# Input layer's matmuls split over two halves of the rows, in three trips instead of nine units

**Trace summary.** The page is one execution under the profiler, slowest core; times in us unless marked ns, Lnnn a source line. Parts: engine busy times, 40 slices in busy tenths (PEclk is TensorE's granted clock), DMA queues, the critical chain, the costliest instruction groups (busy, mean ns, idle before and its releaser), DMA issues.

```text
span 1851.7 us, 39602 instructions
## 1 busy us (share of the span) xinstructions
PE 1728.8 (93%) x14208; PEld 1445.6 (78%) x14208; DVE 1230.9 (66%) x2833; ACT 872.3 (47%) x1954; POOL 620.5 (34%) x683
## 2 busy tenths in 40 slices
PE   0499999999999999999999999999999999999996
PEld 0497887878788787878878788887878878788865
DVE  7858577584856748476684857658485775848563
ACT  2215536264453626445363544626355362644554
POOL 2324334142433414243241423424143341424121
PEclk9999999999999999999999999999999999999979
DMA  7122233323223332322333232233422333223222
GB/s 135 18 52 55 56 66 84 65 70 70 68 59 69 76 75 66 71 63 61 65 83 79 59 69 61 72 66 76 86 55 56 69 80 65 71 46 73 57 68 68
DMA packets 219803, 125.29 MB, mean 68 GB/s; under 512 B 118744, under 2 KB 217432, under 8 KB 217432
## 3 DMA queue, kind: packets, MB, share of 16 engines
q1 hardware_dynamic: 219608, 122.76, 30.5%
HBM read 23.59 MB, written 18.87 MB: 23 GB/s over the span
## 4 chain that ended last, share of the span: by engine, by line
PE 43%; issue 24%; POOL 16%; DVE 11%; ACT 4%; DMA 1%; POOLq 1%; SPq 0%; DVEq 0%; ACTq 0%
PE conv_ps L827 18%; POOL yg L426 9%; PE dw_ps L915 8%; PE inv_ps L850 6%; POOL x_lo L410 3%; PE two_ps L840 3%; DVE patches L707 3%; PE two_ps L890 2%; DVE st L621 2%; PE two_ps L877 2%; PE inv_ps L900 2%; PE inv_ps L877 1%; POOL xt L401 1%; ACT yg L495 1%; ACT z L490 1%
## 5 line engine op out<-in xcount | busy, mean ns | idle before, releaser
L827 PE MATMUL conv_ps<-x_hi,taps_lo 128*128 128x288 f32 x1728 | 568.0, 329 | 0.0
L827 PE MATMUL conv_ps<-x_hi,taps_hi 128*128 128x288 f32 x1728 | 534.6, 309 | 21.1 <-DVE taps_lo L785 21.1
L827 PE MATMUL conv_ps<-x_lo,taps_hi 128*128 128x288 f32 x1728 | 539.1, 312 | 0.0
L426 POOL TENSOR_TENSOR yg<-yg,fft_col 80x576 f32<-80x576 f32 x256 | 292.6, 1143 | 442.2 <-ACT yg L495 441.9
L490 ACT ACTIVATE z<-inv_ps 64x288 f32<-64x288 f32 (+2 forms) x768 | 302.2, 393 | 162.4 <-PE inv_ps L900 146.5
L727 DVE COPY z<-inv_ps 64x288 f32<-64x288 f32 (+2 forms) x768 | 331.2, 431 | 70.2 <-PE inv_ps L900 53.9
L827 PEld LDWEIGHTS conv_ps<-x_hi,taps_hi 128*128 128x128 f32 x1728 | 328.0, 190 | 54.0 <-issue 27.2
L827 PEld LDWEIGHTS conv_ps<-x_hi,taps_lo 128*128 128x128 f32 x1728 | 327.7, 190 | 30.2 <-issue 24.2
L827 PEld LDWEIGHTS conv_ps<-x_lo,taps_hi 128*128 128x128 f32 x1728 | 327.8, 190 | 24.6 <-issue 23.8
L410 POOL TENSOR_TENSOR x_lo<-xt,x_hi 128x288 fp32r<-128x288 f32 x192 | 153.2, 798 | 459.2 <-ACT x_hi L461 459.2
L717 DVE TENSOR_TENSOR yg<-two_ps,fft_col 80x288 f32<-80x288 f32 x512 | 208.8, 448 | 141.5 <-PE two_ps L890 140.3
(11 more groups left out here) (107 smaller groups left out, 1783.8 us busy)
## 6 DMA issues: line engine op xcount, KB each, us to landing
zside<-z SPq DMA_DIRECT2D x768, 78.0 KB, 2.8
x<-in_x_dram SPq DMA_DIRECT2D x64, 288.0 KB, 5.9
xb<-x SPq DMA_DIRECT2D x256, 72.0 KB, 2.1
out_dram<-xb SPq DMA_DIRECT2D x64, 288.0 KB, 4.3
dw<-in_dw_taps_dram SPq DMA_DIRECT2D x4, 1024.0 KB, 15.0
wout<-in_w_out_dram SPq DMA_DIRECT2D x8, 4.0 KB, 1.9
zside<-in_c_grid_dram SPq DMA_DIRECT2D x1, 121.5 KB, 2.1
xb<-in_l_weight_dram SPq DMA_DIRECT2D x4, 12.0 KB, 1.6
```

Source lines behind the costliest of these rows:

```text
L426: pool.tensor_tensor(spectrum[0:NFR, m % YRING], spectrum[0:NFR, m % YRING], fft2_col[0:NFR, GC * m:GC * (m + 1)].unsqueeze(2).broadcast_t ...
L827: done = mm(conv_ps[a % CONV_BANKS][:, 0:CN], taps[:, j, dx, :], data[:, j, :, dx:dx + W], start=(i == 0), stop=(i == MACS - 1))
```

**Starting point.**

| | us |
|---|---|
| median of 3 runs | 1856.41 (1856.40 to 1858.66) |
| profiled execution: its own time | 1853.89 |
| its span in the trace | 1851.7 |
| TensorE busy | 1728.8 (93%) |
| VectorE busy | 1230.9 (66%) |
| ScalarE busy | 872.3 (47%) |
| GpSimd busy | 620.5 (34%) |
| mean granted TensorE clock | 0.993 |

**Task.**

```python
x = x + L0_conv(gn(x))            # 9x9, 32 -> 32
x = x + L1_conv(gn(x))
# L1_conv:
x = conv1x1(x, w_in) + b_in       # the input layer, 32 -> 64
f = rfft2(patches 8x8 of x) * fft1
y = gelu(concat(f.real, f.imag))
x = irfft2(complex(y) * fft2)
x = gelu(depthwise7x7(x) + b_dw)
x = conv1x1(x, w_out) + b_out
```

**Patch.** The input layer's table keeps only two columns for the band (`q % 2`), since rows 0 to 63 hold bands 0 and 1 and rows 64 to 127 hold bands 2 and 3. Each position is now two matmuls, one on each half of the rows, with 64 x 2 = 128 moving columns, into two different PSUM banks. Six positions (a row of patches) make a trip, in two thirds of three positions; a trip fills 384 columns of four banks and runs in one step. The three trips run in steps 10, 13 and 16. VectorE copies four banks of 384 columns for each trip. The convolution's shares of steps 10 to 17 rise from 3 to 8, which makes those of all other steps smaller, since the sum of matmuls is fixed.

```diff
-WIN_STEP, DFT_STEP, IDFT_STEP, DW_STEP = 9, 18, 20, 25
+WIN_TRIPS = (10, 13, 16)
+WIN_POS = PAIRS // 2
+DFT_STEP, IDFT_STEP, DW_STEP = 18, 20, 25
...
-CONV_WEIGHT = [20 if n == 0 else 3 if n < DFT_STEP else 16 if n < IDFT_STEP else 14 if n < DW_STEP
+CONV_WEIGHT = [20 if n == 0 else 3 if n < 10 else 8 if n < DFT_STEP else 16 if n < IDFT_STEP else 14 if n < DW_STEP
                else 10 if n < DFT_STEP + GROUPS else 12 if n < IDFT_STEP + GROUPS else 9 for n in range(STEPS)]
...
-        win = sb("win", [P, C2, BANDS])
+        win = sb("win", [P, C2, 2])
...
-        NWIN = BR * PAIRS // 2
+        NWIN = 4 * len(WIN_TRIPS)
...
-        def win_units(n):
-
-            return range(n - WIN_STEP, n - WIN_STEP + 1) if 0 <= n - WIN_STEP < NWIN else range(0)
+        def win_trips(n):
+
+            return [r for r, step in enumerate(WIN_TRIPS) if step == n]
...
-                nc.scalar.activation(win[C * q:C * q + C, :, q], win_in[C * q:C * q + C, :], ACT.Copy).then_inc(win_laid, 1)
+                nc.scalar.activation(win[C * q:C * q + C, :, q % 2], win_in[C * q:C * q + C, :], ACT.Copy).then_inc(win_laid, 1)
...
-                    for w in (win_units(n) if spectral else ()):
-
-                        dve.wait_ge(win_done, NWIN * last + w + 1)
-                        v.tensor_tensor(patches[:, :, :].rearrange("p o (q t) -> p o q t", q=BANDS)[:, :, :, 2 * w:2 * w + 2],
-                                        win_ps[w % 4][:, :].rearrange("p (t o q) -> p o q t", t=2, o=C2),
-                                        bin_row[:, :].unsqueeze(2).unsqueeze(3).broadcast_to([P, C2, BANDS, 2]), ALU.add).then_inc(win_ready, 1)
+                    for r in (win_trips(n) if spectral else ()):
+                        for bank in range(4):
+                            third, h = divmod(bank, 2)
+                            dve.wait_ge(win_done, NWIN * last + 4 * r + bank + 1)
+                            at = PAIRS * r + WIN_POS * third
+                            v.tensor_tensor(patches[:, :, :].rearrange("p o (q t) -> p o q t", q=BANDS)[:, :, 2 * h:2 * h + 2, at:at + WIN_POS],
+                                            win_ps[bank][:, 0:P * WIN_POS].rearrange("p (t o q) -> p o q t", t=WIN_POS, o=C2),
+                                            bin_row[:, :].unsqueeze(2).unsqueeze(3).broadcast_to([P, C2, 2, WIN_POS]), ALU.add).then_inc(win_ready, 1)
...
-                    for w in (win_units(n) if spectral else ()):
-
-                        r = 2 * w // PAIRS
+                    for r in (win_trips(n) if spectral else ()):
+
                         pe.wait_ge(xbn_ready, BR * last + r + 1)
-                        if w >= 4:
-                            pe.wait_ge(win_ready, NWIN * last + w - 3)
-                        if w == 2 and output:
+                        if r:
+                            pe.wait_ge(win_ready, NWIN * last + 4 * r)
+                        elif output:
                             pe.wait_ge(out_ready, UNITS * last)
-                        for t in (2 * w, 2 * w + 1):
-                            j = t % PAIRS
-                            done = mm(win_ps[w % 4][:, BANDS * C2 * (t % 2):BANDS * C2 * (t % 2 + 1)],
-                                      xbn[:, r, 2 * j:2 * j + 2, :].rearrange("p a n -> p (a n)"),
-                                      win[:, :, :].rearrange("p o q -> p (o q)"), start=True, stop=True)
-                        done.then_inc(win_done, 1)
+                        for third in range(2):
+                            for t in range(WIN_POS):
+                                j = WIN_POS * third + t
+                                for h in range(2):
+                                    rows = slice(PX * h, PX * (h + 1))
+                                    done = mm(win_ps[2 * third + h][:, P * t:P * (t + 1)],
+                                              xbn[rows, r, 2 * j:2 * j + 2, :].rearrange("p a n -> p (a n)"),
+                                              win[rows].rearrange("p o q -> p (o q)"), start=True, stop=True)
+                                    if t == WIN_POS - 1:
+                                        done.then_inc(win_done, 1)
```

**After the run.** The edit saved 1.4% of the run time.

| | before | after |
|---|---|---|
| median, us | 1856.54 | 1832.46 |
| runs, us | 1856.40 to 1858.66 | 1827.18 to 1833.68 |
| profiled execution, its own time | 1853.89 | 1827.18 |
| its span | 1851.7 | 1825.3 |

The ratio is 0.9862, 95% interval 0.9841 to 0.9883: faster by 1.4%. The profiled execution is the quickest of the four, so its span differs by 26.4 us where the medians differ by 24.1.

The account below looks back on a forecast made before the run. TensorE was taken to set the pace: 1.0 us less for each of 48 trips, 48 us, less a quarter for waits, gives -36 us and 1820 us. Range 1798 to 1848 us; faster by over 0.2% given 0.86.

Parts of the forecast that it names:

- do the halves overlap: In a trip's input matmuls: passes and loads on the two 64-row halves overlap, as in the forward transform; 0.12 us per pair.
- a trip's cost: Six input-layer positions on TensorE: 12 pairs, 1.4 us, plus about 0.1 each side for layout change; 1.6 us against 2.6.
- The discount for waits: Of 48 us saved on TensorE, a quarter is taken off for VectorE's copies and latency in transform groups, leaving -36 us.
- the loss in the transform groups: Moved convolution matmuls leave about one less in each transform group to hide the latency through ScalarE and GpSimd.
- The copies themselves: VectorE's copies go from nine of 512 elements to twelve of 384, about as long; the transform already waits for them.
- The strongest way to the other side: A 128-wide load for one half blocks the other's: passes at 0.12 us, trip 3.1 us, kernel near 1880; slower given 0.10.

**Why the prediction was right in its direction and range, and where its sum was off.**

**The main cause.** The kernel became 1.4% faster (1856.5 to 1832.5 us) because the input layer's matmuls now sit on two halves of TensorE's rows, and a pass on one half runs beside a pass on the other. The 24 passes of a trip take 1.54 us. With both matmuls of each position on the same half (such a kernel leaves two of the four bands out of its result, and is otherwise the same), 24 passes take 2.88 us and the kernel 1879.7 us, 1.4% slower than the kernel before. With the positions left as single matmuls on all rows, but with the trips and the new shares of the convolution, it took 1860.0 us, 0.2% slower than the kernel before. Half the columns in each matmul gain nothing by themselves, since there are twice as many matmuls (2.88 us a trip against 2.6 before); the overlap is the gain.

**The step "do the halves overlap" held.** It was read from the forward transform of the same kernel, which already lay on two halves of 64 rows; in the changed kernel the two halves' passes begin as pairs, 0.01 us apart. The Trainium skill, page "TensorE: Matmul & The Clock Gate", section "The mechanism" under row and column tiling, states that weight loads for different row groups overlap with matmuls in flight; the trace agrees, with 24 loads and 24 passes in 1.54 us against 2.88 on one half.

**The term that was mis-sized: a trip's cost.** It was put at 1.6 us, twelve pairs for 1.4 and 0.2 for the change of layout, 1.0 us less than before. It is 1.72 us, 0.86 less. The pairs follow at 0.112 us, so twelve are 1.34 us, and the rate was near enough. The ends were priced too cheap: they take 0.38 us, not 0.2. The step from the last convolution matmul is 0.22 us instead of 0.14, that from the first pair to the second 0.18 to 0.21, that from the last pair to the full-row matmul behind it 0.20, and the next one 0.24 instead of 0.14. On all 128 rows a group of passes had no such ends: four passes cost 0.86 us, 0.215 each, and twelve in a row follow at 0.216. The Trainium skill's page "TensorEngine Tiling (Array Packing)", section "Key Properties", says that a change of the tiling mode drains TensorE; the gaps on both sides of a trip, 0.22 us ahead of it and 0.24 us behind the first full-row matmul, where 0.14 is usual, agree. Over the whole kernel, each of the 16 passes has 2.3 us less TensorE work (107.2 to 104.9 us busy), 37 us in all, where 48 us were forecast. Three trips at 0.86 us would have given 2.6 us a pass; where the other 0.3 us went is not shown.

**The discount for waits came out about right, but partly by luck.** I took off a quarter, 12 us, for VectorE's copies and for latency in the transform groups. Standing time grew by 0.6 us a pass, about 10 us, but as the difference of larger terms. The wait ahead of the transform, 1.46 us a pass, went away, and two others took its place. One is new and a choice of this code: a trip waits until all four banks of the trip before are copied, 0.85 us a pass. With the first half of the trip waiting only for its own two banks the kernel took 1822.3 us (0.9817 of the kernel before, against 0.9862), and its steady pass was 0.7 us shorter, so most of this wait was a loss. The other, 1.06 us a pass more ahead of and among the depthwise matmuls, comes from moving convolution matmuls forward: with the new shares alone TensorE's 21.9 us of waits ahead of the transform fell to 1.2, but those ahead of the depthwise matmuls rose from 10.2 to 26.1 us, and the kernel gained only 0.2% (1851.0 us). I had expected the loss in the transform groups; from the first transform to the first depthwise matmul TensorE stays busy (22.19 of 22.19 us), and the wait appears ahead of the depthwise matmuls behind them. So the kernel had about 27 us to gain by these sums, against 26.4 between the two profiled executions and 24.1 between the medians, where 36 were forecast. The copies themselves, said to be about as long as before, are 0.45 us a pass longer (twelve at 0.55 us instead of nine at 0.68).

**Neither part of the change gains much alone.** The split and the trips with the old shares took 1866.5 us, slower than before. From the first input matmul to the first transform (the window, about 14 us of a pass) VectorE has some 12 to 13 us of work (copies, statistics, additions), and a TensorE that is done sooner only waits for it, 2.49 us in one piece; then its clock drops. The moved convolution matmuls put work into that time, and the saving is taken in the later steps: the trace has 27 more of them in the window (60 instead of 33) and 11 and 15 fewer in the two stretches behind it. The window went from 14.1 to 14.5 us, those two stretches together from 75.2 to 72.9 us. The kernel with the old shares also waits for all four banks ahead of a trip; whether the split would gain with them and a finer wait was not run, and stays open.

**The strongest way to the other side** was that a wide weight load for one half blocks the other's, so that passes follow at 0.12 us, a trip costs 3.1 us and the kernel ends near 1880 us. It did not happen, but its price was right: with all passes on one half they follow at 0.11 us, a trip costs 3.06 us with its ends, and the kernel took 1879.7 us.

**What to carry to other kernels.**

An operand that is block-diagonal over bands of rows, with zeros everywhere else, can be split over the halves of the rows. Each position here then costs 1.72 / 6 = 0.29 us instead of 2 x 0.216 = 0.43. The two ends of a group cost 0.38 us beyond its pairs, so I would collect such matmuls into few, long groups (shorter groups were not run: an estimate from these rows), but let each part of a group wait only for its own banks. And give the time saved on one engine other work in the same stretch, if a second engine fills that stretch: otherwise, as in the kernel with the old shares, it turns into a wait, and the wait can lower the clock as well.

**What the runs showed of the hardware that was not expected.**

- TensorE's records show passes on the two halves starting out of program order. With six passes of one half ahead of six of the other, twice in a trip, the trip took 1.83 us. Strict order of starts would allow only three overlapped pairs in 24 passes, an estimated 21 x 0.11 = 2.3 us without the ends; the records have nine. A pass of the trip's second three positions began at 998.26 us, ahead of passes of the first three at 998.37 and 998.48. The order of the two halves in the code cost 0.29 us a trip, far less than the overlap is worth (1.34).
- In these traces short waits cost no clock and longer ones did. Waits of 0.85 us a pass, and of 1.46 us in the kernel before, left the granted clock at 1.00 in the window and behind it. After one of 2.49 us, with the old shares, it was 0.69 and then 0.50 (1.2 GHz), and the convolution matmuls followed at 0.24 instead of 0.14 us. From that wait's end a trip, a small matmul for the mean and six convolution matmuls took 4.09 us; at the spacings of the full clock they are 1.54 + 0.24 + 4 x 0.14 + 0.14 + 0.22 = 2.7 us, so the wait cost about 1.4 us more than itself. The single wait of 4.63 us in the changed kernel's first pass with an input layer was followed by a low clock too. Two rows of the changed kernel behind that wait (columns as in the other stretches):

```profile
141.40:144.00 2.60, 2.60 (x24) 2.56 (x24) 2.56 (x8) 1.56 (x2) 2.52 (x5) 0.50 0.03 6
146.50:149.00 2.50, 2.50 (x18) 1.90 (x18) 0.22 (x1) 0.00 (x0) 0.00 (x0) 1.00 0.00 0
```
